# Weight loads and chunk rows moved beside other stages of a two-layer graph kernel, with a projection bias added elsewhere

## The chip, the cores and the metric

One core of a Trainium2 chip. The metric is device microseconds of one execution, as the median over several runs; lower is better. The kernel is one program: five engines (TensorE or PE for matrix products, VectorE or DVE, ScalarE or ACT, GpSimd or POOL, SyncE or SP) each run their own instruction list and meet through semaphores. All data are 32-bit.

## The reference

A graph of 6250 nodes with 256 features and 100000 edges, sorted by destination. Two layers, each a graph attention, a mixer and a feed-forward, with residuals:

```python
xn = _layernorm(x)
x = x + gatv2_twice(xn, edges) + hyperbolic_mixer(xn)
x = x + routed_feed_forward(_layernorm(x))
xn = _layernorm(x)
x = x + elu(gat(xn, edges)) + (taylor_attention(xn) @ Wproj.T + bproj)
x = x + slice_attention(_layernorm(x))
```

In a graph attention every edge gets a logit for each head, the logits are exponentiated and normalised over the edges that end in the same node, and each node sums its sources' rows with these weights. `bproj` is the projection bias that the change moves.

## The kernel before, in words

X, the node features, stays on chip as 50 tiles of 125 nodes. The program is a row of stages. Each is a Python function under `@phase` (L103) with one block of instruction lists, and at its end `close_phase` (L84) puts another block in which POOL clears the stage's semaphores. Blocks end with a barrier over all engines, so that no engine begins a stage before every engine has finished the one before.

In order: **setup** (L156) builds indices from the sorted destinations. SP loads `dsti`, `dstTi`, `srcT` and, once VectorE has zeroed its tiles, the column `rn_i` (L244, the first destination of the next partition), then columns and rows of destinations (L245 to L257) and X (L121, L122). ACT writes zeros over two DRAM buffers (L273, L276 and after) from a zero tile. VectorE casts the indices (L313), counts in a loop of 50 tiles with TensorE (L325 to L333, L402, L404), and has then the first edge of each node, `start_i` (L351). SP writes these to DRAM (L262, L263) and reads them back shifted by one node into `es1_i` (L265), and VectorE goes on with a chain of small operations (L353 to L389). Then **w0** (a `load` stage), **ln0** (norm), **tb0** (`node_tables`, the tables that edges gather from), **bn** (a `load`), **fold_batch_norm** (L644, VectorE and TensorE alternate, POOL has no work), **prepare_mixer** (L3151: zeroes `bd`, loads its blocks and the mixer's constants and the attention vectors `att`, multiplies `bd`), **cr0** (`chunk_rows`, L3184: POOL gathers the first row of each chunk of edges, SP stores them into `edge_rows`), **e0** (`edge_layer`, the mixer of half the nodes beside it), **w1**, **j0** (`join_chunks`), **n0** (`node_groups`), **cr1**, **e1**, **j1**, **n1**, **fw**, **ln1**, **ff** (`routed_feed_forward`), **ln2**, **w2**, **fold_attention**, **tb1**, **w3**, **attention_sums**, **cr2**, **e2** (`edge_layer_heads`, L1199), **w4**, **j2**, **n2**, **w5**, **ln3**, **fold_slices**, **slice_sums**, **w6**, **slice_attention**, **slice_rows**.

A `load` stage (L3001) has SP issue its transfers and wait for all of them, and nothing else in it.

**e2** takes the edges in 100 blocks of 8 chunks of 125. For each block SP loads destination rows and `edge_rows8`, POOL gathers the source rows chunk by chunk (L1261) into one of four buffers, VectorE and TensorE make logits, maxima and weights, and TensorE sums the weighted rows (L1405, which counts up `agg` for each chunk). POOL waits for the whole block that used its buffer before:

```python
for k in range(blocks):
    pool.wait_ge(S["agg"], CB * (k + 1))
    for c in range(CB):
```

Beside this, `AttentionRows` (L2306) does the other attention for two tiles of nodes at a time, a group for every four blocks, its steps placed by hand between the steps of the blocks. Its two one-row matmuls put biases into PSUM by an outer product with ones: L2477 for the queries, L2500 for the projection, ahead of the projection matmuls L2504. VectorE adds the projected rows to X (L2391).

**n2** combines the pieces of each node, five tiles at a time in ten steps. For self loops it ends with an elu: `neg` (L1747) is the negative part, which ACT exponentiates (L1805), and L1748 is max(h, 0) − 1; L1750 adds the two and L1751 adds them to X.

Of the kernel before, what the change touches and what calls it, by code (L numbers as in the profile page):

```python
# [8 lines left out]
ALU = mybir.AluOpType  # L9
ACT = mybir.ActivationFunctionType  # L10
AX = mybir.AxisListType
F32 = mybir.dt.float32
# [6 lines left out]
CB = 8  # L19
# [135 lines left out]
@phase  # L155
def setup(nc, m, a):  # L156
# [21 lines left out]
    m.starts = m.dram("starts", (N + 1, 1), I32)  # L178
# [11 lines left out]
    m.s_zrest = m.lasting_sem("s_zrest")  # L190
    s_ld, s_ldc, s_io, s_mk = m.sem("ix_ld"), m.sem("ix_ldc"), m.sem("ix_io"), m.sem("ix_mk")
    s_q, s_cmp, s_st, s_ii = m.sem("ix_q"), m.sem("ix_cmp"), m.sem("ix_st"), m.sem("ix_ii")
    c_dve, c_pool, s_d12, s_rel = m.sem("ix_dve"), m.sem("ix_pool"), m.sem("ix_d12"), m.sem("ix_rel")
    with ExitStack() as st:
# [18 lines left out]
        es1_i = sb("es1_i", [P, NT], I32)  # L213
# [4 lines left out]
        last = sb("last", [1, 1], I32)  # L218
# [18 lines left out]
        def _(sp):  # L237
# [21 lines left out]

            sp.wait_ge(s_st, 1)  # L260
            with nc.allow_non_contiguous_dma(reason="a column of indices"):
                sp.dma_start(m.starts[0:N].rearrange("(t p) a -> p (t a)", p=P), m.start_i[:]).then_inc(s_ii, 16)  # L262
                sp.dma_start(m.starts[N:N + 1], last[:]).then_inc(s_ii, 16)  # L263
                sp.wait_ge(s_ii, 32)
                sp.dma_start(es1_i[:], m.starts[1:N + 1].rearrange("(t p) a -> p (t a)", p=P)).then_inc(s_ii, 16)  # L265
# [35 lines left out]
        def _(dve):  # L301
            ch = Chain(dve, c_dve)
            dve.memset(last[:], E)
# [4 lines left out]
            ch.link(dve.memset(rn_i[:], 2 * N))  # L308
            dve.memset(zero[:], 0.0).then_inc(s_mk, 1)
# [82 lines left out]
        def _(pe):  # L392
            pe.wait_ge(m.s_const, 2)
            pe.sem_inc(s_q, DEPTH)
            with pe.Fori(0, NT // 2) as i:
                for b in range(2):
# [4 lines left out]
                    for j in range(2):  # L401
# [3 lines left out]
                              ).then_inc(s_q, 1)  # L405

# [5 lines left out]
def norm_stats(nc, m, tag, ball=False):  # L412
# [4 lines left out]
    with ExitStack() as st:  # L417
# [7 lines left out]
        def _(dve):  # L425
# [47 lines left out]
            ch.link(dve.tensor_tensor(m.rfac[:], m.fac[:], m.rstd[:], ALU.mult))  # L473

# [169 lines left out]
def fold_batch_norm(nc, m, wc, bnb, gram, gamma, beta):  # L644
# [5 lines left out]
    with ExitStack() as st:  # L650
# [7 lines left out]
        ps_w = st.enter_context(nc.psum_tensor("bn_pw", [128, 4, 512], F32))  # L658
        block = st.enter_context(nc.Block())

# [2587 lines left out]
```

## Time and profile before

| | us |
|---|---|
| median of 3 runs | 6979.34 (6965.6 to 6991.5) |
| the profiled execution's own time | 6954.57 |
| its span, first to last instruction | 6952.9 |
| mean granted clock of TensorE | 0.749 |

The profiled execution is 24.8 us under the median of the runs. Busy times below are those of the one profiled execution. Times in a timeline count from the span's start. A bracket behind a timeline row, such as [30.54 <-DMA rn_i], is the idle time of that engine before the instruction and what ended it; PEq and the like are an engine's sequencer, which is what a barrier shows as. In a table of windows, "(x120)" counts instructions, PEclk is the clock that the throttle granted to TensorE (1.00 is 2.4 GHz, 0.50 is 1.2 GHz) and DMA share the mean busy share of the 16 DMA engines. A 32-bit matmul runs as two passes and shows as two instructions.

### The profile page before, as it was taken

The numbers are of one execution on the slowest core, as the hardware profiler recorded it, in microseconds if no ns is written. First come the engines' busy times: TensorE is split into PE (matmuls) and PEld (weight loads), VectorE is DVE, ScalarE is ACT, GpSimd is POOL, SyncE is SP. The second block draws the span as 40 slices with busy tenths as digits, with TensorE's granted clock in tenths as the row PEclk, the third lists the DMA queues.
The fourth block names the chain that finished last, engine by engine and source line by source line (L and its number), as shares of the span: only waits on it lengthen the run. The fifth ranks groups of instructions, "written<-read, shape, count | busy, mean of one in ns | idle before, by whom it ended". The sixth has DMA issues, their size and how long they took to land. (4 is left out here: it accounts for less than half of the span.)

```text
span 6952.9 us, 99256 instructions
## 1 busy us (share of the span) xinstructions
PE 4773.0 (69%) x24188; PEld 3533.2 (51%) x24188; DVE 4507.9 (65%) x11166; ACT 1860.4 (27%) x4782; POOL 3419.5 (49%) x2761
## 2 busy tenths in 40 slices
PE   5546666675346676675399578688888888870397
PEld 3436566564245665564278333355555555540256
DVE  5448778786357877775645456566666666657783
ACT  0212222222012222222233122233333333320122
POOL 0358888884678888884200300255555555523000
PEclk9856666666556666665599789788888888885698
DMA  8134444443234444442100100266666666634101
GB/s 263 35 72 107 101 106 104 108 102 69 47 92 104 107 104 107 104 107 47 28 1 1 40 11 0 54 160 157 152 158 158 159 156 157 153 90 101 24 0 43
DMA packets 993549, 641.13 MB, mean 92 GB/s; under 512 B 764242, under 2 KB 904695, under 8 KB 993445
## 3 DMA queue, kind: packets, MB, share of 16 engines
q1 hardware_dynamic: 480293, 260.65, 15.4%
q0 software_dynamic: 198592, 175.45, 12.0%
q10 hardware_dynamic: 314560, 203.84, 11.1%
q8 instruction: 42, 0.69, 0.0%
q14 instruction: 62, 0.51, 0.0%
HBM read 408.11 MB, written 228.59 MB: 92 GB/s over the span
## 5 line engine op out<-in xcount | busy, mean ns | idle before, releaser
L972 POOL DMA_INDIRECT e_gt<-tl,srcT x1600 | 2013.9, 1259 | 498.6 <-issue 484.1
L1261 POOL DMA_INDIRECT e_gt<-th,srcT x800 | 974.9, 1219 | 716.7 <-PE e_po L1405 496.6
L1098 PE MATMUL e_pa<-e_er,e_same 125*125 125x64 f32 x3200 | 516.3, 332 | 107.1 <-DVE e_same L1014 107.1
L1098 PEld LDWEIGHTS e_pa<-e_er,e_same 125*125 125x125 f32 x3200 | 515.0, 252 | 127.4 <-DVE e_same L1014 108.0
L1123 PE MATMUL e_po<-e_vals,e_same 125*125 125x68 f32 x3200 | 537.3, 331 | 0.0
L1405 PE MATMUL e_po<-e_gt,e_same 125*125 125x264 f32 x1600 | 512.1, 453 | 13.9 <-ACT e_out L1442 4.9
L1123 PEld LDWEIGHTS e_po<-e_vals,e_same 125*125 125x125 f32 x3200 | 507.2, 245 | 23.7 <-issue 0.9
L633 POOL DMA_INDIRECT edge_rows<-tb_own,tb_slot x100 | 119.2, 1192 | 782.5 <-issue 701.5
L1166 ACT ACTIVATE e_out<-e_po 125x272 f32<-125x272 f32 x400 | 157.5, 394 | 1102.2 <-PE e_po L1123 1093.4
L1014 DVE TENSOR_SCALAR e_same<-e_dstb,dstT 125x125 f32<-125x125 int32 x1600 | 390.2, 350 | 17.8 <-DMA e_er<-edge_rows 15.7
L1442 ACT ACTIVATE e_out<-e_po 125x264 f32<-125x264 f32 x800 | 308.8, 389 | 341.3 <-PE e_po L1405 322.6
L1405 PEld LDWEIGHTS e_po<-e_gt,e_same 125*125 125x125 f32 x1600 | 279.2, 209 | 214.6 <-ACT e_out L1442 186.4
L2547 ACT ACTIVATE ar_fT<-ar_pf 128x500 f32<-128x500 f32 x400 | 220.2, 585 | 548.2 <-PE ar_pf L2449 547.9
L1107 PE MATMUL e_pt<-ident,e_lg 125*32 125x125 f32 x200 | 69.5, 348 | 427.8 <-DVE e_lg L1029 427.8
L1380 PE MATMUL e_pa<-e_er,e_same 125*125 125x8 f32 x1600 | 225.1, 276 | 130.0 <-issue 109.5
L1380 PEld LDWEIGHTS e_pa<-e_er,e_same 125*125 125x125 f32 x1600 | 222.4, 222 | 153.1 <-issue 144.1
L1624 POOL DMA_INDIRECT n_first<-pieces,start_i x150 | 200.3, 1336 | 168.8 <-DVEq L1740 113.8
L829 PE MATMUL e_mx_pt<-ident,mx_o 125*128 125x125 f32 x200 | 54.8, 429 | 318.0 <-DVE mx_o L778 318.0
L2449 PE MATMUL ar_pf<-ident,ar_feats 125*128 125x125 f32 x1600 | 253.7, 307 | 13.2 <-DVE ar_t L2398 13.2
L1107 PEld LDWEIGHTS e_pt<-ident,e_lg 125*32 125x32 f32 x200 | 24.9, 124 | 457.3 <-issue 457.2
L2449 PEld LDWEIGHTS ar_pf<-ident,ar_feats 125*128 125x128 f32 x1600 | 198.7, 157 | 108.7 <-issue 78.2
L2362 DVE TENSOR_TENSOR ar_feats<-ar_qn,ar_pw 125x512 f32<-125x512 f32 x400 | 250.1, 672 | 0.0
(575 smaller groups left out, 10486.8 us busy)
## 6 DMA issues: line engine op xcount, KB each, us to landing
e_dstb<-in_dst_dram SPq DMA_DIRECT2D x300, 437.5 KB
pieces<-e_out ACTq DMA_DIRECT2D x100, 952.0 KB
pieces<-e_out ACTq DMA_DIRECT2D x200, 252.0 KB
e_er<-edge_rows SPq DMA_DIRECT2D x200, 224.0 KB
e_gt<-tl,srcT POOLq DMA_INDIRECT x1600, 3.0
edge_rows<-zero ACTq DMA_DIRECT2D x25, 1000.0 KB, 21.1
e_dstb<-in_dst_dram SPq DMA_DIRECT2D x300, 50.8 KB
e_gt<-th,srcT POOLq DMA_INDIRECT x800
```

The lines of the kernel that those rows point to most:

```text
L972: pool.indirect_dma_start(out=gt[k % GB][:, c, :], out_offset=None, in_=table, in_offset=bass.IndirectOffsetOnAxis(ap=m.srcT[:, k * CB + c ...
L1014: ins = dve.tensor_scalar(same[x.g][:, c, :], dstb[x.b][:, c, :], m.dstT[:, bass.ds(x.k * CB + c, 1)], None, ALU.is_equal)
L1098: mm = pe.matmul(ps_a[:, c * rw:(c + 1) * rw], same[x.g][:, c, :], er[x.b][:, c, :], start=True, stop=True)
L1123: mm = pe.matmul(ps_o[f % 2][:, c * vw:(c + 1) * vw], same[x.g][:, cc, :], vals[x.b][:, cc, :], start=True, stop=True)
L1261: pool.indirect_dma_start(out=gt[k % GB][:, c, :], out_offset=None, in_=table, in_offset=bass.IndirectOffsetOnAxis(ap=m.srcT[:, k * CB + c ...
L1380: mm = pe.matmul(ps_a[:, c * heads:(c + 1) * heads], same[x.g][:, c, :], er[x.b][:, c, :], start=True, stop=True)
L1405: pe.matmul(ps_o[c % 2][:, 0:vw], same[x.g][:, c, :], gt[x.g][:, c, :], start=True, stop=True).then_inc(S["agg"], 1)
L1442: act.activation(out[x.b][:, c, 0:vw], ps_o[c % 2][:, 0:vw], ACT.Copy).then_inc(S["r"], 1)
L1624: pool.indirect_dma_start(out=first[q % 2][:, j, :], out_offset=None, in_=pieces, in_offset=bass.IndirectOffsetOnAxis(ap=m.start_i[:, q * ...
L2362: dve.tensor_tensor(self.feats[f][:, a].rearrange("p h (s c) -> p h s c", s=4), bass.AP(self.qn, h * KW + 4 * b + 1, [[2 * H1 * KW, P], [K ...
L2449: mm = pe.transpose(self.ps_f[f][:, (h * 2 + a) * P:(h * 2 + a + 1) * P], self.feats[u % 4][:, a, 2 * f + h, :], self.m.ident[0:P, 0:P])
L2547: act.activation(self.fT[f].rearrange("p h a n -> p (h a n)"), self.ps_f[f][:, 0:4 * P], ACT.Copy).then_inc(self.s_ev, 1)
```

## The change: what it does

`load` becomes a class. Its transfers are begun on SP's list in one stage, and a wait stands in the same or a later one:

```diff
-@phase
-def load(nc, m, tag, pairs):
...
+class Load:
+    def __init__(self, nc, m, name, pairs):
+        self.nc, self.sem, self.pairs = nc, m.lasting_sem(name), pairs
+    def begin(self, sp):
+        with self.nc.allow_non_contiguous_dma(reason="columns of weights"):
+            for dst, src in self.pairs:
+                sp.dma_start(dst, src).then_inc(self.sem, 16)
+    def arrived(self, eng):
+        eng.wait_ge(self.sem, 16 * len(self.pairs))
```

All load stages go. w0 now holds the old w0, the two vectors of bn and all that prepare_mixer loaded (22 transfers); it is begun at the end of setup's SP list, behind X, and waited for there. w1, with the second set of attention vectors, is begun at the end of e0's SP list and waited for in j0. fw is begun and waited for in j1, behind that stage's own first load. w2 holds the old w2, w3, w4 and the projection bias as 125 equal rows (`late`); begun in ff, waited for in ln2. The small weights of w5 are begun at the end of e2 and waited for in j2; its large one, `wl`, is begun and waited for in ln3. w6 is begun and waited for in slice_sums, and its last matrix, `w7`, begun in slice_attention, where TensorE waits for it ahead of the last matmuls. The stages get lists of what to begin and what is due:

```diff
+            for x in early:
+                x.begin(sp)
+            for x in early:
+                x.arrived(sp)
```

Setup, beside that (the zero fills wait for the four index loads; the round trip of the starts becomes two matmuls with a shifted identity and a corner row; `bd`, `tiny` and `lnmax` are set here):

```diff
             act.wait_ge(s_mk, 2)
+            act.wait_ge(s_ld, 64)
...
             ch.link(dve.memset(rn_i[:], 2 * N))
+            ch.link(dve.memset(mixer.bd[:], 0.0))
             dve.memset(zero[:], 0.0).then_inc(s_mk, 1)
...
-            dve.tensor_copy(m.start_i[:], es[:]).then_inc(s_st, 1)
-            dve.wait_ge(s_ii, 48)
-            ch.link(dve.tensor_copy(es1[:], es1_i[:]))
+            ch.step(dve.tensor_scalar(corner[:], nio[0:1, :], P - 1.0, None, ALU.is_equal))
+            ch.link(dve.tensor_copy(after[:, 0:NT - 1], es[0:1, 1:NT]))
+            dve.sem_inc(s_st, 1)
+            dve.wait_ge(s_q, DEPTH + NT + 1)
+            ch.link(dve.tensor_copy(es1[:], ps_q[0][:, 0:NT]))
...
+            pe.wait_ge(s_st, 1)
+            pe.matmul(ps_q[0][:, 0:NT], m.ident[0:P, 1:P + 1], es[:], start=True, stop=False)
+            pe.matmul(ps_q[0][:, 0:NT], corner[:], after[:], start=False, stop=True).then_inc(s_q, 1)
```

prepare_mixer goes: its memsets are in setup, its loads in w0, its multiply in fold_batch_norm. cr0 goes into fold_batch_norm and cr2 into attention_sums, on POOL and SP (cr1 stays a stage):

```diff
+        firsts = ChunkRows(nc, m, st, "cr0", table, rows)
         block = st.enter_context(nc.Block())
+        @block.gpsimd
+        def _(pool):
+            firsts.pool(pool)
+        @block.sync
+        def _(sp):
+            firsts.sync(sp)
...
                 dve.tensor_scalar(mub[:, k, :], m.ones[:], gram[:, k, D:D + 1], None, ALU.mult).then_inc(s_mu, 1)
+            ch.link(dve.tensor_tensor(mixer.bd[:], mixer.bd[:], dwc[:].unsqueeze(2).to_broadcast([128, 6, 128]),
+                                      ALU.mult))
```

In e2 POOL waits by chunk, and the projection's bias matmul goes; the bias comes in through n2 (`bias2` is `late`):

```diff
             for k in range(blocks):
-                pool.wait_ge(S["agg"], CB * (k + 1))
                 for c in range(CB):
+                    pool.wait_ge(S["agg"], CB * k + c + 1)
                     pool.indirect_dma_start(out=gt[k % GB][:, c, :], out_offset=None, in_=table,
...
                 pe.wait_ge(self.s_y, 2 * last + 2)
-                pe.matmul(self.ps_y[0:P, 0:2 * D], m.ones[32:33, 0:P], self.rows[32:33, :], start=True, stop=False,
-                          skip_group_check=True)
                 for a in range(2):
                     for j in range(2):
                         mm = pe.matmul(self.ps_y[0:P, a * D:(a + 1) * D], self.y[:, j, a * P:(a + 1) * P],
-                                       self.wproj[:, j, :], start=False, stop=(j == 1), skip_group_check=True)
+                                       self.wproj[:, j, :], start=(j == 0), stop=(j == 1))
...
-                ch.link(dve.tensor_scalar(hs[:], hs[:], 0.0, -1.0, ALU.max, ALU.add))
+                ch.link(dve.scalar_tensor_tensor(hs[:], hs[:], 0.0, bias2[:].unsqueeze(1).to_broadcast([P, TG, width]),
+                                                 ALU.max, ALU.add))
...
+            if self_loops:
+                ch.link(dve.tensor_scalar(bias2[:], bias2[:], -1.0, None, ALU.add))
```

In ff the tile `y_all` goes and the product is evacuated into `xT_all`, whose layout is by pairs of tiles now:

```diff
-                act.activation(y_all[:, 2 * g:2 * g + 2, :], ps_y[g % 2][:], ACT.Copy).then_inc(s_ev, 1)
+                act.activation(xT_all[0:P, g, :, :], ps_y[g % 2][:], ACT.Copy).then_inc(s_ev, 1)
```

## Rows read from the trace of the kernel before

**Rows 1.** The page, part 1: busy time, share of the span, instructions.
```profile
PE 4773.0 (69%) x24188; PEld 3533.2 (51%) x24188; DVE 4507.9 (65%) x11166; ACT 1860.4 (27%) x4782; POOL 3419.5 (49%) x2761
```

**Rows 2.** Windows (length; busy PE, PEld, DVE, ACT, POOL; PEclk, DMA share, GB/s): the seams.
```profile
184.54:193.81 9.27, 0.00 (x0) 0.00 (x0) 0.00 (x0) 0.37 (x1) 0.00 (x0) 0.50 0.38 106
345.69:351.50 5.81, 0.00 (x0) 0.00 (x0) 0.00 (x0) 0.05 (x1) 0.00 (x0) 0.50 0.46 135
379.92:419.20 39.28, 0.00 (x0) 0.00 (x0) 1.75 (x4) 0.00 (x0) 8.11 (x8) 0.50 0.16 37
1708.25:1730.29 22.04, 0.00 (x0) 0.00 (x0) 0.00 (x0) 0.00 (x0) 0.00 (x0) 0.50 0.11 28
3412.63:3425.70 13.07, 0.00 (x0) 0.00 (x0) 0.00 (x0) 0.35 (x1) 0.00 (x0) 0.50 0.67 180
3866.53:3872.70 6.17, 0.00 (x0) 0.00 (x0) 0.00 (x0) 0.00 (x0) 0.00 (x0) 0.50 0.31 85
4013.95:4021.28 7.33, 0.00 (x0) 0.00 (x0) 0.00 (x0) 0.00 (x0) 0.00 (x0) 0.50 0.48 146
4450.07:4464.74 14.67, 0.00 (x0) 0.00 (x0) 0.00 (x0) 0.00 (x0) 8.11 (x8) 0.50 0.07 4
6220.68:6224.27 3.59, 0.00 (x0) 0.00 (x0) 0.00 (x0) 0.00 (x0) 0.00 (x0) 0.50 0.10 36
6495.57:6504.53 8.96, 0.00 (x0) 0.00 (x0) 0.00 (x0) 0.60 (x1) 0.00 (x0) 0.50 0.28 79
6805.63:6814.50 8.87, 0.00 (x0) 0.00 (x1) 0.00 (x0) 0.00 (x0) 0.00 (x0) 0.60 0.52 124
```

**Rows 3.** Timeline (start us, us, engine, line): VectorE in setup.
```profile
33.85 0.58 DVE L313 CAST dst<-dsti 125x800 f32<-125x800 int32 x1 [30.54 <-DMA rn_i<-in_dst_dram]
...
171.59 0.19 DVE L353 CAST es<-es_i 125x50 f32<-125x50 int32 x1 [32.37 <-DMA es_i<-starts]
...
182.86 0.17 DVE L389 CAST rest_i<-dfc 100x8 int32<-100x8 f32 x1
```

**Rows 4.** Windows: the last edge stage and the first edge stage.
```profile
4470.00:6217.00 1747.00, 1508.14 (x7750) 977.55 (x7750) 1109.58 (x2724) 652.15 (x1625) 971.26 (x797) 0.85 0.63 153
420.00:1706.00 1286.00, 862.71 (x4500) 757.82 (x4500) 990.94 (x2649) 364.44 (x976) 1006.95 (x800) 0.65 0.44 102
```

**Rows 5.** Timeline: the end of fold_batch_norm.
```profile
377.58 0.96 DVE L708 TENSOR_TENSOR bnb<-beta,bn_mean 125x768 f32<-125x768 f32 x1
```

**Rows 6.** Windows: setup between the first fill and 140 us.
```profile
3.40:140.00 136.60, 86.95 (x300) 53.38 (x300) 92.72 (x309) 0.00 (x0) 0.00 (x0) 1.00 0.96 331
```

**Rows 7.** Windows: prepare_mixer while the attention vectors land.
```profile
392.00:396.00 4.00, 0.00 (x0) 0.00 (x0) 0.00 (x0) 0.00 (x0) 0.00 (x0) 0.50 0.07 19
```

**Rows 8.** Groups (busy us, mean ns | idle before, releaser) of the last edge stage.
```profile
L2500 PE MATMUL ar_py<-qrow,ones 1*125 1x512 f32 x50 | 47.3, 1046 | 1.0 <-DVE ar_y L2382 1.0
...
L1261 POOL DMA_INDIRECT e_gt<-th,srcT x797 | 971.3, 1219 | 711.0 <-PE e_po L1405 496.6 <-issue 214.4
```

**Rows 9.** Timeline: TensorE around the two one-row matmuls of a group.
```profile
5199.91 2.07 PE L2500 MATMUL ar_py<-qrow,ones 1*125 1x512 f32 x2
...
5201.90 3.78 PE L2504 MATMUL ar_py<-wproj,ar_y 128*125 128x256 f32 x8
...
5318.90 1.12 PE L2477 MATMUL ar_pw<-qrow,ones 1*125 1x512 f32 x2
```

**Rows 10.** Windows: ahead of the bias matmul, and during it.
```profile
5195.00:5198.00 3.00, 1.57 (x19) 1.20 (x12) 2.49 (x5) 1.64 (x4) 2.42 (x2) 1.00 0.52 148
5199.90:5201.90 2.00, 2.00 (x3) 0.49 (x2) 1.90 (x9) 1.07 (x2) 1.70 (x2) 0.50 0.91 222
```

**Rows 11.** Groups of the last node stage on VectorE.
```profile
L1748 DVE TENSOR_SCALAR n_h<-n_h 125x1280 f32<-125x1280 f32 x10 | 10.0, 1005 | 0.0
...
L1750 DVE TENSOR_TENSOR n_h<-n_h,n_neg 125x1280 f32<-125x1280 f32 x10 | 14.9, 1493 | 4.9 <-ACT n_neg L1805 4.9
```

**Rows 12.** Waits (us in total, times, longest) of VectorE, last edge stage.
```profile
DVE e_z L1314 <- DMA e_gt<-th,srcT: 8.6, 2, 4.8
```

More of the change, by code:

```diff
@@ L302, in _ @@
             ch = Chain(dve, c_dve)
-            dve.memset(last[:], E)
+            ch.step(dve.memset(after[:], float(E)))
+            ch.step(dve.memset(mixer.tiny[:], MIN_NORM ** 2))
+            ch.step(dve.memset(mixer.lnmax[:], -log(MAX_ATANH)))
             dve.memset(pvr_i[:, 0:1], -1)
@@ L904, in edge_layer @@
 @phase
-def edge_layer(nc, m, tag, heads, width, table, rows, pieces, att, mixer, tile0=0):
+def edge_layer(nc, m, tag, heads, width, table, rows, pieces, att, mixer, tile0=0, ahead=()):
     hb = CB * heads
@@ L964, in _ @@
                     spray(sp, er[b][:], rows_v[k], s_db[b])
+            for x in ahead:
+                x.begin(sp)
         @block.gpsimd
@@ L1198, in edge_layer_heads @@
 @phase
-def edge_layer_heads(nc, m, tag, heads, width, table, rows, pieces, weights):
+def edge_layer_heads(nc, m, tag, heads, width, table, rows, pieces, weights, ahead=()):
     hb = CB * heads
@@ L1253, in _ @@
                     spray(sp, er[b][:], rows_v[k], s_db[b])
+            for x in ahead:
+                x.begin(sp)
         @block.gpsimd
@@ L1876, in _ @@
                                pattern=[[1, P]], channel_multiplier=-1).then_inc(s_k, 1)
+        @block.sync
+        def _(sp):
+            for x in ahead:
+                x.begin(sp)
         @block.tensor
@@ L2660, in slice_sums, with _ @@
         block = st.enter_context(nc.Block())
+        @block.sync
+        def _(sp):
+            for x in ahead:
+                x.begin(sp)
+            for x in ahead:
+                x.arrived(sp)
         @block.vector
@@ L2814, in slice_attention, with _ @@
         block = st.enter_context(nc.Block())
+        @block.sync
+        def _(sp):
+            late.begin(sp)
         def head(x, h):
@@ L2996, in feed1 @@
[L2996 to L3010 removed]
+                wx = sb3("wx", [128, 2, WS])
@@ new lines, in layers, with __init__, pool, sync @@
+            join_chunks(nc, m, "j2", H1, W1, m.pieces1, m.rest1, due=(w5,))
+            node_groups(nc, m, "n2", H1, W1, m.pieces1, m.rest1, bias, bias2=late, self_loops=(m.th, m.td))
+        feed1(nc, m, a, out, ws)
+class ChunkRows:
+    def __init__(self, nc, m, st, tag, table, rows):
+        self.m, self.table, self.rows = m, table, rows
+        self.s_g, self.s_o = m.gather_sem(f"{tag}_g"), m.sem(f"{tag}_o")
+        self.first = st.enter_context(nc.sbuf_tensor(f"{tag}_first", [CP, CK, table.shape[1]], F32))
+    def pool(self, pool):
+        for k in range(CK):
+            pool.indirect_dma_start(out=self.first[:, k, :], out_offset=None, in_=self.table,
+                                    in_offset=bass.IndirectOffsetOnAxis(ap=self.m.df_i[:, k:k + 1], axis=0)
+                                    ).then_inc(self.s_g, 16)
+    def sync(self, sp):
+        sp.wait_ge(self.s_g, 16 * CK)
+        sp.dma_start(self.rows.rearrange("(k p e) w -> p k e w", k=CK, p=CP)[:, :, 0, :], self.first[:]
+                     ).then_inc(self.s_o, 16)
+        sp.wait_ge(self.s_o, 16)
@@ L3193, in _ @@
         def _(pool):
-            for k in range(CK):
-                pool.indirect_dma_start(out=first[:, k, :], out_offset=None, in_=table,
-                                        in_offset=bass.IndirectOffsetOnAxis(ap=m.df_i[:, k:k + 1], axis=0)
-                                        ).then_inc(s_g, 16)
+            firsts.pool(pool)
         @block.sync
         def _(sp):
-            sp.wait_ge(s_g, 16 * CK)
-            sp.dma_start(rows.rearrange("(k p e) w -> p k e w", k=CK, p=CP)[:, :, 0, :], first[:]).then_inc(s_o, 16)
-            sp.wait_ge(s_o, 16)
+            firsts.sync(sp)
 def layout(z):
@@ L3227, in kernel_program @@
         m.dst = a["dst"]
[L3228 to L3232 removed]
+        resident(m)
+        layers(nc, m, a, out)
 def kernel(**inputs):
```

311 lines of the change are left out of this document (144 added, 167 removed).

## The prediction, made before the changed kernel was seen running

> **What bounds the kernel now.** I read the page's busy shares first, then the timeline at each seam between two stages, then the groups and waits of the long stages. No engine fills the span: the busiest, TensorE, has 69% [rows 1]. So the end is set stage by stage, and what a change is worth is read from the stage it is in. The change touches three kinds of time.
>
> First, the seams. Every stage ends with a barrier of all engines, and between two computing stages there is often a stage that only loads weights or fetches chunk rows. [Rows 2] has one line per such stretch, from its first instruction to the first of the next computing stage. The reader is to see the zeros: TensorE and VectorE do nothing there (but for the bd memset and multiply), and whatever is late, all five engines wait for it. Second, the setup stage, whose VectorE chain begins late and is broken once [rows 3]. Third, the attention beside the last edge stage, where TensorE is busy 1508 of 1747 us [rows 4].
>
> **The seams.** A stage that falls away gives back the length of its stretch, since the next stage's first instruction comes to stand where the load's first stood (barrier and table loads are paid in either case). From [rows 2], in order of time after setup: the two batch-norm vectors 5.81; prepare_mixer with the first chunk rows 39.28; w1 22.04; fw 13.07; w2 6.17; w3 7.33; the chunk rows of the last edge stage 14.67; w4 3.59; w5 8.96; w6 8.87. Sum **129.8 us**. What hides each load afterwards, and what it costs if the cover is gone:
>
> - bd's zeroing goes to setup's VectorE ahead of the zero tile, where the index loads cover it. bd's multiply goes into fold_batch_norm behind the mean broadcasts, where VectorE then waits for TensorE anyway. Without cover the two cost VectorE's 1.75 us of that stretch [rows 2].
> - The first chunk rows go onto POOL and SP in fold_batch_norm. POOL and SP have nothing else queued there. Gathers, store, landing and barrier of the later chunk rows took 14.67 us together [rows 2]; fold_batch_norm runs 27 us, from 351.5 (the end of its load's stretch) to 378.5 [rows 5]. So some 12 us are spare. In attention_sums the cover is longer still.
> - w1 stands at the end of the edge stage's SP queue, behind its last row loads; nothing is queued behind it there, so it goes out while the last blocks are computed, and the wait is at the end of join's SP program. fw stands behind join's own first load, on a queue with nothing after it. w2, merged with w3 and w4, has the whole feed-forward; w5 the end of the last edge stage and join; wl has a norm; w6 has slice_sums; w7 is waited for by TensorE right ahead of the last matmuls of its stage. None took more than 22 us with issue, landing and barrier by its line in [rows 2].
>
> Bounds for the sum: 136 above (the stores also stop delaying their neighbours) and 115 below, if join or bn grows by some us each for the company of the loads.
>
> The row against this: POOL's gathers will run beside VectorE work. In the first edge stage VectorE is busy 991 of 1286 us and 800 gathers cost 1006.95, which is 1.26 each [rows 4], against 1.01 in the stretch where VectorE rests [rows 2]. So company costs at most 0.25 a gather, 2 us for eight, and 12 us are spare. The Trainium skill (SBUF — State Buffer, on who interferes with whom) says that a GpSimd-issued DMA is locked out of descriptor writing while VectorE holds the shared port, and gives 620 ns against 3100 ns; by that, eight gathers would take 17 us more, fold_batch_norm would end some 5 us later, and the sum would be 125. The 1.26 us of this kernel is nearer to the case than that figure, so I stay with the rows.
>
> **Setup and w0.** VectorE's first cast waits 30.54 us for a column of 125 indices [rows 3]: ScalarE's zero fills are let go first and the small load queues behind them. With the fills waiting for the four index loads, I let the cast, now at 33.85, start at 8 to 9 us, an estimate: the column goes out behind the memsets at about 4, and a single small load, w4, took 3.59 with its barrier [rows 2]. That is 25 us earlier. The 32.37 us in which the starts go out to memory and come back [rows 3] become two small matmuls and a copy, some 2 us by my estimate: 30 less. So VectorE's chain, which ended at 183.0, would end at 183.0 − 25 − 30 = 128.
>
> But that is not the end any more. From 3.4 to 140 the 16 DMA engines are 96% busy [rows 6], with zeros, index columns and X; that is 131 us of work, and with the fills let go 5 us later it ends near 142. Behind X, on the same queue, now come the 22 loads of w0. Their price is not shown in that place. From below: their own share of the engines, 9.27 × 0.38 + 5.81 × 0.46 + about 4 in prepare_mixer [rows 2], 10 us, partly under the rest of the zeros: end 148. From above: the loads one after the other as they stood, 9.3 + 5.8 + 20.4, less three fixed landings: 28, end 170. I take 15, because the attention vectors, eight loads of the same 31 KB, drain at 19 GB/s with a DMA share of 0.07, one engine of sixteen [rows 7], for about 12 us, whatever the others do: end at 157. A barrier later, at 158, the norm begins, which began at 193.81: **gain 36 us**, bounds 22 and 45.
>
> **The bias matmul.** In each of 25 groups a matmul of one row (two passes) put the bias in ahead of the projection: 47.3 us in all [rows 8], 2.07 a group where it stands in full [rows 9]. Its other copy, for the queries, takes 1.12 [rows 9] and stays. The difference is the clock: the stretch of the bias matmul has 0.50 granted, the one shortly before 1.00; before it fell TensorE had been busy 1.57 of 3 us [rows 10]. TensorE's waits in this stage are for VectorE and ScalarE results that themselves begin from its own earlier matmuls, so a TensorE that is 2 us ahead is not simply caught by another engine. If the low stretch stays where it is in time, the projection and what follows fill it and only the full-clock price comes back: 25 × 1.12 = 28. If it shrinks with the work, 25 × 2.07 = 52. Without the bound on TensorE, 0. I take **38**.
>
> What it costs elsewhere: in the node stage ten operations go from 1.005 us to the 1.49 of a two-operand one, 4.9 us in all, and the wait behind them for ScalarE is just those 4.9 us [rows 11]; plus one small add at the start, under the first gathers. I take 1, at most 5.
>
> **Waits by chunk.** VectorE waited for these gathers 8.6 us in the whole stage [rows 12], so at most that is won. The price of seven more waits per block is not shown; below POOL's slack, 496.6 us in which it waited for TensorE [rows 8], it costs nothing. I take 0. The product evacuated into xT_all instead of y_all is the same instruction to another address: 0.
>
> **Sum.** 129.8 + 36 + 38 − 1 = 203 us off the profiled execution's 6954.6, so 6752. That execution is 24.8 us below the median of the three runs, 6979.3, and runs of the new kernel should scatter alike, so I say **6775**.
>
> **Rivals.**
> 1. *TensorE is not what sets the end of the last edge stage*: its 2 us a group are spent waiting for VectorE's maxima or ScalarE's evacuation. For: VectorE is busy 64% there with long chains. Against: 86% busy TensorE. Gain 165: 6814. Chance 0.16.
> 2. *The low-clock stretch goes as well*. The projection's eight passes took 3.78 at the low clock [rows 9], half of that at full; with what follows some 2.3 us a group more, 57 in all: 6719. For: it starts just where the bias matmul stood. Against: the same one-row matmul for the queries did not bring it on. Chance 0.08.
> 3. *w0 is late*: X, zeros and w0 share saturated engines, and w0's single-engine loads queue behind X there. Setup ends at 175 or later and the gain is 15 or less: 6797 or more. Chance 0.10.
> 4. *Slower: POOL becomes the bound of the last edge stage.* A gather and its gap take 1.22 + 0.30, eight of them 12.2 us, in a block of 17.5 (1747 over 100). From 0.66 us a wait on, POOL decides; to eat the other 165 us, and the 38, a block must grow by 2.0, which is (17.5 + 2.0) / 8 = 2.44 a gather, 0.92 more than now. For: each gather now starts only on a semaphore that TensorE raises, and no row shows that wait taken eight times a block. Against: the first edge stages keep 1.26 beside as busy a VectorE, and POOL's 496.6 us of slack must be gone first. Above 2.44 it is slower. Chance 0.06, half of it beyond the point where nothing is left.
> That a load does not leave the path is part of 3.
>
> **How the numbers follow.** Forecast 0.60, rivals 0.16, 0.08, 0.10, 0.06. All but the fourth are faster by over 0.5%, 35 us, about what a measurement of this kernel can tell from no change: 0.94. The fourth is split: same 0.03, slower 0.03. The range: unknown costs together at their low ends give 115 + 22 − 5 = 132, or 6847; at their high ends 136 + 45 + 52 = 233, or 6746, and rival 2 reaches 6719. So 6715 to 6845.
>
> **What would show it.** In the new profile: no gap over 2.5 us at the ten seams; the first cast at 8 to 10 us; no gap after start_i; the norm's first statistics at 150 to 168, with SP's w0 loads the last to end before it; first edge stage about 81 us earlier than now; no chunk gather in a stretch of its own but the middle one; the last edge stage 1705 to 1715 us long instead of 1747, its POOL still waiting hundreds of us for TensorE. I am wrong if a seam's gap comes back under another name (a wait for arrival at the end of setup, join or a norm), or if that last edge stage keeps its length.

## The result, and the profile after

The changed kernel takes 6700.7 us (median of 4 runs, 6686.0 to 6705.8) against 6984.2 before: ratio 0.9595, 95% interval 0.9575 to 0.9614, 283 us less. The forecast was 204 us less. The direction and the mechanism of the seams and of setup held; the gain was larger than the range allowed, and the surplus lies in one stage. The two profiled executions differ by 268.5 us (6954.57 to 6686.03). By stretches, each from VectorE's first instruction in one stage to its first in the next:

| stretch | forecast gain, us | measured, us |
|---|---|---|
| setup to the first norm | 36 | 33.1 |
| tables and batch-norm vectors | 5.8 | 6.4 |
| prepare_mixer and first chunk rows | 39.3 | 39.4 |
| w1 | 22.0 | 22.4 |
| fw | 13.1 | 12.0 |
| w2 | 6.2 | 6.1 |
| tables and w3 | 7.3 | 11.6 |
| chunk rows of the last edge stage | 14.7 | 13.9 |
| **last edge stage and w4** | **41.6** | **101.0** |
| join, node stage and w5 | 8.0 | 7.2 |
| slice sums and w6 | 8.9 | 11.8 |
| all others | 0 | 3.8 |
| sum | 203 | 268.7 |

The page of the changed kernel, first line and part 1, answers to [rows 1]:

```profile
span 6684.3 us, 98887 instructions
...
PE 4641.2 (69%) x24142; PEld 3467.3 (52%) x24142; DVE 4500.5 (67%) x11168; ACT 1862.2 (28%) x4782; POOL 3413.6 (51%) x2761
```

TensorE's busy time fell by 132 us although its instructions fell by only 46 of 24188 (the 50 of the bias, which took 47.3 us [rows 8], went; setup's two new matmuls added 4). So the same instructions ran faster somewhere.

The timeline of VectorE at the seams answers to [rows 2]; the bracket at the end of each row is VectorE's idle time ahead of the stage:

```profile
312.04 0.48 DVE L713 TENSOR_SCALAR bn_mub<-ones,gram 128x128 f32<-128x128 f32 x2 [6.88 <-PEq L90]
...
340.80 0.16 DVE L1035 MEMSET e_gate<- 32x126 f32 x1 [1.94 <-PEq L90]
...
1629.33 0.73 DVE L1569 MEMSET j_gate<- 4x801 f32 x1 [1.99 <-PEq L90]
...
3308.86 16.43 DVE L439 BATCH_NORM_STATS2 ln_st<-X  x50 [2.20 <-PEq L90]
...
3749.99 0.69 DVE L3166 TENSOR_TENSOR fa_prod<-wg,wg_att 128x512 f32<-128x512 f32 x1 [1.26 <-PEq L90]
...
3887.13 0.48 DVE L2142 MEMSET as_zero<- 125x512 f32 x1 [7.07 <-PEq L90]
...
4316.92 0.16 DVE L1326 MEMSET e_gate<- 64x126 f32 x1 [2.49 <-PEq L90]
...
5975.23 0.73 DVE L1569 MEMSET j_gate<- 8x801 f32 x1 [3.10 <-PEq L90]
...
6248.04 16.43 DVE L439 BATCH_NORM_STATS2 ln_st<-X  x50 [2.03 <-PEq L90]
```

Where 4 to 39 us stood, a barrier of 1.3 to 3.1 us is left. The two larger idles, 6.88 and 7.07, are the ends of the table stages, where VectorE has finished and POOL's scatters and SP's stores have not. So the sign that was forecast, no gap over 2.5 us, fails at three of the nine, and no load stands in any of them.

The timeline of setup and the first norm answers to [rows 3 and 6]:

```profile
12.90 0.58 DVE L316 CAST dst<-dsti 125x800 f32<-125x800 int32 x1 [8.61 <-DMA rn_i<-in_dst_dram]
...
22.20 2.18 SPq L121 DMA_DIRECT2D X<-in_x_dram  x1
...
24.43 99.69 SPq L122 DMA_DIRECT2D X<-in_x_dram  x1
...
124.15 4.18 SPq L3079 DMA_DIRECT2D wlr<-in_L_gnn_Wl_dram  x1
...
130.57 0.17 DVE L394 CAST rest_i<-dfc 100x8 int32<-100x8 f32 x1
...
143.99 7.13 SPq L3079 DMA_DIRECT2D att<-in_L_gnn_att_dram  x8
...
160.72 16.43 DVE L439 BATCH_NORM_STATS2 ln_st<-X  x50 [29.98 <-PEq L90]
```

The first cast comes at 12.90 instead of 33.85, and the chain ends at 130.57 instead of 183.0; VectorE then waits 30 us. SP's second X transfer holds its queue for 99.69 us, while the zero fills run, and only at 124 can w0 go out. Its last issue ends at 151.1, and the norm begins at 160.72.

The timeline of fold_batch_norm shows the chunk rows under their new cover:

```profile
312.44 0.95 DVE L714 TENSOR_TENSOR bd<-bd,dwc 128x768 f32<-128x768 f32 x1
...
312.82 1.49 POOL L3238 DMA_INDIRECT cr_first<-tr,df_i  x1 [5.47 <-issue]
...
314.61 1.02 POOL L3238 DMA_INDIRECT cr_first<-tr,df_i  x1 [0.30 <-issue]
...
324.95 0.31 SPq L3244 DMA_DIRECT2D edge_rows<-cr_first  x1
```

The first gather, beside the bd multiply, took 1.49 us, the others 1.00 to 1.02 (of these only the last ran beside a VectorE instruction, another two-operand one; the six between ran while VectorE stood idle), and the store goes out at 325 in a stage that ends shortly ahead of 340: the cover holds with some 12 us to spare.

The last edge stage is where the surplus lies. To compare its steady part I take the 24 groups from the first reciprocal of the attention (L2410 before, L2460 after) to the last. Windows of the kernel before and of the changed one (length; busy time of PE, PEld, DVE, ACT, POOL; granted clock; DMA share; GB/s):

```profile
4540.75:6191.80 1651.05, 1435.65 (x7428) 928.45 (x7424) 1061.16 (x2599) 626.06 (x1561) 914.54 (x751) 0.86 0.64 154
```

```profile
4391.38:5947.94 1556.56, 1340.30 (x7380) 884.79 (x7376) 1053.71 (x2599) 626.17 (x1561) 911.07 (x751) 0.89 0.67 163
```

94.5 us are gone, 3.94 a group (68.8 to 64.9 on average), and TensorE's busy time fell by as much, 95.3; its idle time is 9.0 us a group in both. The 48 bias instructions account for some 45 us of that (24/25 of the 47.3 in [rows 8]). The other 50 us are the same 7380 instructions, run at a mean granted clock of 0.89 where the window before has 0.86. Most of it is in the weighted sums; their group in the whole stage, before and after:

```profile
L1405 PE MATMUL e_po<-e_gt,e_same 125*125 125x264 f32 x1600 | 512.1, 453 | 13.9 <-ACT e_out L1442 4.9 <-DVE e_gt L1345 2.1
```

```profile
L1435 PE MATMUL e_po<-e_gt,e_same 125*125 125x264 f32 x1600 | 467.4, 416 | 17.0 <-ACT e_out L1472 5.2 <-DVE e_gt L1375 2.1
...
L1291 POOL DMA_INDIRECT e_gt<-th,srcT x798 | 968.1, 1213 | 618.7 <-PE e_po L1435 434.4 <-issue 184.3
```

and a stretch of the changed kernel's timeline, which answers to [rows 9]:

```profile
5142.46 3.50 PE L2552 MATMUL ar_py<-wproj,ar_y 128*125 128x256 f32 x8
...
5146.17 4.73 PE L1435 MATMUL e_po<-e_gt,e_same 125*125 125x264 f32 x16
```

The projection still falls into a low stretch (3.50 us after 3.78). What got faster is mostly elsewhere. In the changed kernel every group has three low stretches, and before most have; here they are in one group before, then in one group of the changed kernel, each line one stretch in which 0.50 is granted:

```profile
5165.55:5175.79 10.24, 10.24 (x41) 7.03 (x40) 9.19 (x26) 2.78 (x8) 2.50 (x3) 0.50 0.39 100
5199.68:5206.51 6.83, 6.83 (x15) 3.75 (x13) 5.84 (x19) 1.07 (x2) 5.60 (x5) 0.50 0.95 215
5216.75:5220.16 3.41, 3.41 (x19) 1.96 (x17) 3.27 (x13) 0.44 (x1) 2.80 (x3) 0.50 1.00 176
```

```profile
4978.74:4985.57 6.83, 6.45 (x34) 5.29 (x34) 6.19 (x19) 0.44 (x1) 0.10 (x1) 0.50 0.27 55
5012.88:5016.29 3.41, 3.41 (x10) 2.21 (x8) 3.27 (x13) 1.06 (x2) 2.46 (x2) 0.50 1.15 213
5026.53:5029.94 3.41, 3.41 (x17) 1.83 (x16) 3.31 (x13) 0.00 (x0) 2.42 (x2) 0.50 1.04 217
```

The second is the place of the bias matmul and the projection. The first reaches into the group's first sixteen weighted sums before, and ends ahead of them in the changed kernel:

```profile
5171.43 6.27 PE L1405 MATMUL e_po<-e_gt,e_same 125*125 125x264 f32 x16
```

```profile
4985.99 4.72 PE L1435 MATMUL e_po<-e_gt,e_same 125*125 125x264 f32 x16
```

POOL still waits 434 us for TensorE (496.6 before, [rows 8]).

Over the 24 groups, the time at the low level at the three places is, in us a group, by the clock that the traces record (the runs are those of the next section):

| kernel | first | at the bias | third | sum |
|---|---|---|---|---|
| before | 9.0 | 7.8 | 3.1 | 19.9 |
| changed; runs 2 and 12 | 6.8 | 3.4 | 3.4 | 13.7 |
| run 1, bias matmul back | 8.5 | 8.0 | 3.3 | 19.8 |
| run 11, one row there | 8.4 | 8.1 | 3.4 | 19.9 |
| run 5, 128 rows there | 9.0 | 5.6 | 3.0 | 17.5 |
| run 4, stage untouched | 10.1 | 3.4 | 6.1 | 19.6 |
| run 8, stage untouched | 10.1 | 3.6 | 6.3 | 19.9 |

### The profile page after: what moved, and what is told of

It is laid out like the page before. It is cut to its first block and busy times, and to the rows that moved or that the text cites. A ratio compares the mean times of both kernels' runs of the same rounds, so it can differ in the third digit from the quotient of the medians.

```text
span 6684.3 us, 98887 instructions
## 1 busy us (share of the span) xinstructions
PE 4641.2 (69%) x24142; PEld 3467.3 (52%) x24142; DVE 4500.5 (67%) x11168; ACT 1862.2 (28%) x4782; POOL 3413.6 (51%) x2761
## 5 line engine op out<-in xcount | busy, mean ns | idle before, releaser
L1126 PE MATMUL e_pa<-e_er,e_same 125*125 125x64 f32 x3200 | 508.5, 328 | 68.1 <-DVE e_same L1042 68.1
L1435 PE MATMUL e_po<-e_gt,e_same 125*125 125x264 f32 x1600 | 467.4, 416 | 17.0 <-ACT e_out L1472 5.2
L1435 PEld LDWEIGHTS e_po<-e_gt,e_same 125*125 125x125 f32 x1600 | 248.7, 188 | 201.1 <-ACT e_out L1472 181.0
L1054 DVE TENSOR_TENSOR e_z<-e_pa,e_gt 125x512 f32<-125x512 f32 x200 | 136.3, 682 | 191.6 <-DMA e_gt<-tl,srcT 191.2
```

Source lines behind the costliest of these rows:

```text
L1126: mm = pe.matmul(ps_a[:, c * rw:(c + 1) * rw], same[x.g][:, c, :], er[x.b][:, c, :], start=True, stop=True)
L1435: pe.matmul(ps_o[c % 2][:, 0:vw], same[x.g][:, c, :], gt[x.g][:, c, :], start=True, stop=True).then_inc(S["agg"], 1)
```

## The experiments

All are made from the changed kernel unless said otherwise; medians are of four runs, ratios against the kernel before on the same chip. "Stage" is the last edge stage, from VectorE's first instruction in it to join's: 1759 us before with w4, 1756 without it, and 1658 in the changed kernel. The windows shown are the 24 groups, as above.

**1. The bias matmul back.**

```diff
                 pe.wait_ge(self.s_y, 2 * last + 2)
+                pe.matmul(self.ps_y[0:P, 0:2 * D], m.ones[32:33, 0:P], self.rows[32:33, :], start=True, stop=False,
+                          skip_group_check=True)
...
```

(and the node stage as before).

> The changed kernel with the bias matmul put back ahead of the projection (and the node stage as before). The last edge stage took 1756 us before and 1658 after, 97 less, where 38 were predicted for the bias matmul. Theory A (the bias matmul costs its own time and keeps the granted clock low behind it): the stage is back at 1745 to 1756 us and the total some 90 us over the changed kernel. Theory B (the matmul costs its own 28 to 52 us, the waits by chunk gave the rest): the stage is 1690 to 1712 us, the total some 45 us over the changed kernel.

6807.4 us, ratio 0.9756 (0.9731 to 0.9781): 107 over the changed kernel; stage 1754.

```profile
4401.52:6052.23 1650.71, 1435.56 (x7428) 927.50 (x7424) 1057.20 (x2598) 625.99 (x1561) 913.16 (x752) 0.86 0.63 154
```

The stage is the old one within 2 us. Theory A: this one edit carries 96 of the 97. Of the 110 us between the two profiled executions the other 14 lie in other stages, 8 of them in the second edge stage, whose code is the same in both.

**2. The waits by block back.**

```diff
             for k in range(blocks):
+                pool.wait_ge(S["agg"], CB * (k + 1))
                 for c in range(CB):
-                    pool.wait_ge(S["agg"], CB * k + c + 1)
```

> The changed kernel with POOL's gathers in the last edge stage waiting for a whole block again. Theory A (bias matmul and clock): the stage stays at 1655 to 1662 us, the total within 10 us of the changed kernel. Theory B (waits by chunk gave the rest): the stage is 1700 to 1715 us, the total some 50 us over the changed kernel, and POOL waits longer but fewer times (one wait a block).

6692.2 us, ratio 0.9590 (0.9560 to 0.9619); stage 1658. The 24 groups and POOL's gathers:

```profile
4396.11:5952.60 1556.49, 1341.43 (x7380) 885.67 (x7376) 1064.05 (x2599) 626.96 (x1561) 915.96 (x751) 0.89 0.67 163
```

```profile
L1291 POOL DMA_INDIRECT e_gt<-th,srcT x798 | 973.1, 1219 | 617.7 <-PE e_po L1435 402.8 <-issue 214.9
```

The waits by chunk are worth nothing: POOL waited for TensorE 93 times instead of 193, 403 instead of 434 us, and VectorE waited 10.1 us for the gathers in both.

**3. Both back.**

```diff
+                pool.wait_ge(S["agg"], CB * (k + 1))
...
+                pe.matmul(self.ps_y[0:P, 0:2 * D], m.ones[32:33, 0:P], self.rows[32:33, :], start=True, stop=False,
```

> The changed kernel with both edits of the last edge stage undone. Both theories: the stage is back at 1750 to 1760 us, some 97 us over the changed kernel. Less than 1745 would mean that something outside these two edits (addresses, what ran before) shortened the stage.

6808.6 us, ratio 0.9755 (0.9726 to 0.9783); stage 1773, 13 us above the bound given, and the total as in run 1. The two edits hold all of the surplus; this stage has the code of the kernel before, but for the loads begun at its end, and is 17 us longer than there, a first sign that its length is not set by its work alone.

**4. w0 begun in the first norm.**

```diff
-            setup(nc, m, a, (w0,), mixer)
-            norm_stats(nc, m, "ln0", ball=True)
...
+            setup(nc, m, a, (), mixer)
+            norm_stats(nc, m, "ln0", ball=True, begun=(wa, w0), due=(wa,))
...
```

(wa holds the four table weights; the rest is waited for at the end of the table stage.)

> The changed kernel with the w0 loads begun in the first norm instead of at the end of setup; the table weights are waited for in the norm, the rest at the end of the table stage. In the changed kernel VectorE idles 30 us at the end of setup while SP issues and awaits w0. If w0 sets the end of setup, the norm's first statistics come at 132 to 138 us instead of 160.7 and the total falls by 22 to 28 us. If X or the zero fills set it, they come at 145 us or later and the total falls by under 16 us.

The timeline of the end of setup:

```profile
130.39 0.17 DVE L394 CAST rest_i<-dfc 100x8 int32<-100x8 f32 x1
...
132.01 0.41 SPq L3081 DMA_DIRECT2D wlr<-in_L_gnn_Wl_dram  x1
...
137.18 3.04 DVE L439 BATCH_NORM_STATS2 ln_st<-X  x9 [6.62 <-DMA X<-in_x_dram]
```

The statistics begin at 137.18, 23.5 us earlier, then held back by X alone: w0 set the end of setup. But the median is 6701.4, ratio 0.9588 (0.9544 to 0.9632), no gain. The four runs took 6669.6, 6681.9, 6720.9 and 6724.2, and the profiled one is of the longer pair. There the last edge stage, whose code is untouched, took 1706 us:

```profile
4377.59:5982.00 1604.41, 1395.99 (x7380) 932.38 (x7376) 1059.14 (x2599) 627.48 (x1561) 913.24 (x752) 0.85 0.64 159
```

Its groups do not last 64.8 us each, as in the changed kernel, but 66.1, 67.0 and 68.4 in turn, at a clock of 0.85. In the profiled run the 23.5 us are won, and this stage takes 47 more. Run 2, on the same chip, has groups of 64.8, so the chip is not the reason. The two shorter runs have no profile.

**5. A matmul of 128 rows in the place of the bias.**

```diff
                 pe.wait_ge(self.s_y, 2 * last + 2)
+                pe.matmul(self.ps_y[0:P, 0:2 * D], m.ones[:, 0:P], self.wproj.rearrange("p j n -> p (j n)"), start=True,
+                          stop=True, skip_group_check=True)
```

> The changed kernel with a matmul of 128 rows and 512 columns (ones times the projection weights) where the bias matmul of one row stood; its result is overwritten by the projection matmuls behind it. Changed kernel: last edge stage 1658 us, 64.8 a group, mean granted clock 0.895 in its middle; with the one-row matmul back 1754, 68.9, 0.857. Theory C (a matmul of one row is what keeps the clock low): only its time comes back, stage 1685 to 1710 us, clock 0.88 or more. Theory D (any 1 to 2 us of TensorE work at that place does it): stage 1745 to 1765, clock 0.85 to 0.86.

6749.6 us, ratio 0.9675 (0.9659 to 0.9691); stage 1717, between the two theories; groups of 66.4, 66.9 and 68.1 in turn.

```profile
4396.36:6011.19 1614.83, 1397.96 (x7428) 922.73 (x7424) 1054.78 (x2599) 624.48 (x1561) 911.70 (x751) 0.87 0.64 158
```

**6. The one-row matmul of the queries twice.**

```diff
+                pe.matmul(self.ps_w[:], m.ones[0:1, 0:P], self.rows[0:1, :], start=True, stop=True,
+                          skip_group_check=True)
                 pe.matmul(self.ps_w[:], m.ones[0:1, 0:P], self.rows[0:1, :], start=True, stop=False,
```

> The changed kernel with the one-row matmul of the query bias done twice (the first result is overwritten), in a stretch with full granted clock: 25 times 1.12 us. Theory C (a one-row matmul lowers the clock wherever it is): the stage is 1730 us or more and the clock under 0.87. Theory D (the place behind the low-activity stretch matters, not the kind): stage 1680 to 1695, clock 0.885 to 0.9. Theory E (the clock follows a rhythm that any change of the group's length may move): anything from 1686 to 1760, with group lengths that alternate.

6776.2 us, ratio 0.9716 (0.9699 to 0.9732); stage 1742, clock 0.85: theory D falls, and the numbers are within what theories C and E allow. Some 25 us of matmuls cost 84; the groups settle at 65.5 and 71.0 in turn.

```profile
4393.58:6032.55 1638.97, 1427.86 (x7428) 953.29 (x7424) 1055.86 (x2598) 625.88 (x1561) 912.95 (x752) 0.85 0.63 155
```

In a group of 71.0 us:

```profile
5096.74 1.02 PE L2529 MATMUL ar_pw<-qrow,ones 1*125 1x512 f32 x2
5097.68 3.65 PE L2533 MATMUL ar_pw<-wq,ar_xT 128*125 128x256 f32 x8
```

Behind the pair of one-row matmuls the clock falls in all ten groups of 71.0, and the query projection takes 3.65 us; in the other groups it takes 1.99, as in every group of the changed kernel.

**7. No query bias.**

```diff
-                pe.matmul(self.ps_w[:], m.ones[0:1, 0:P], self.rows[0:1, :], start=True, stop=False,
-                          skip_group_check=True)
...
```

> The changed kernel without the one-row matmul of the query bias too; it leaves the query bias of the last attention out. Its own time is 25 times 1.12 = 28 us. If the removal has only its own time: stage 1630 us. Theory C (one-row matmuls lower the clock): under 1620. Theory E (rhythm): the stage can also be longer than 1658, up to 1700, with alternating group lengths and a clock under 0.88.

6690.5 us, ratio 0.9591 (0.9575 to 0.9607); stage 1656. Some 27 us of matmuls less, and the groups last 64.8 us as before; the mean clock fell from 0.89 to 0.87 and took nearly all of it back.

```profile
4399.70:5955.64 1555.94, 1347.04 (x7332) 912.76 (x7328) 1055.35 (x2599) 629.02 (x1561) 911.31 (x751) 0.87 0.66 163
```

Theories with a price per matmul, C among them, fail here. What fits runs 4 to 7 is theory E: the groups take up a rhythm with the clock, and an edit moves the time only where it moves the rhythm. It fits because it asks for little: for run 6 it allowed 1686 to 1760.

**8. Zero fills first.**

```diff
             act.wait_ge(s_mk, 2)
-            act.wait_ge(s_ld, 64)
```

> The changed kernel without ScalarE's wait for the index loads, so that the zero fills are let go first again. Theory F (the order in the queues decides when X and w0 can be issued): the first cast is back at 33 to 36 us, X is issued after 100 instead of 22 us, w0 ends later and the first norm begins at 168 to 176 instead of 160.7. Theory G (the bytes alone set the end of setup): the first norm still begins at 158 to 163 us.

```profile
31.33 0.58 DVE L315 CAST dst<-dsti 125x800 f32<-125x800 int32 x1 [27.05 <-DMA rn_i<-in_dst_dram]
...
103.00 32.75 SPq L122 DMA_DIRECT2D X<-in_x_dram  x1
...
135.80 2.00 SPq L3078 DMA_DIRECT2D wlr<-in_L_gnn_Wl_dram  x1
...
172.79 2.38 DVE L438 BATCH_NORM_STATS2 ln_st<-X  x7 [23.58 <-PEq L90]
```

The first cast is back at 31.33, the second X transfer goes out at 103 instead of 24, w0 at 136 instead of 124, and the norm begins at 172.79, 12.1 us later: theory F, the order in the queues. 6746.4 us, ratio 0.9680 (0.9662 to 0.9698). Of the 57 us between the two profiled executions 12 are setup's; the last edge stage holds 49, with 1707 us and the group lengths of run 4, in code that this edit does not touch (the others give some 3 back).

**9 and 10. TensorE's waits filled with matmuls**, without and with the edit of run 4.

```diff
                 if nxt:
+                    if not isinstance(nxt.k, int) or nxt.k >= 4:
+                        n = {1: 1, 3: 2}.get(pos, 0)
+                        if n:
+                            pe.wait_ge(S["r"], CB * (nxt.k - 2) + 2)
+                        for _ in range(n):
+                            pe.matmul(ps_o[0][:, 0:448], m.ones[:, 0:P],
+                                      att.wproj.rearrange("p j n -> p (j n)")[:, 0:448], start=True, stop=True)
                     spread(nxt)
```

> The changed kernel with matmuls of 128 rows and 448 columns, whose result nobody reads, in the two places of a group where TensorE waits for VectorE's logits (two of them in the wait of 2.96 us, one in the wait of 1.42 us; at full clock each takes about 1.0 us). Theory H (the waits and the 8-column matmuls behind them bring the granted clock down): the clock in the middle of the last edge stage rises from 0.895 to 0.94 or more, the group from 64.8 us to 62 or less, the stage from 1658 to 1590 or less. Theory E (a rhythm, whatever TensorE does): groups stay between 64.8 and 69 us and the stage between 1650 and 1760.

> The same with the w0 loads begun in the first norm. Theory H: no low stretch is left to fall into another rhythm, the last edge stage has the same length as in the run without the w0 edit (within 10 us), and the total is 20 to 26 us below that run. Theory E: the stage differs by 20 us or more between the two, as 1658 and 1706 did for the same code.

Run 9: 6717.1 us, ratio 0.9646 (0.9624 to 0.9667); stage 1682, clock 0.89, groups of 63.9, 65.5 and 67.9.

```profile
4405.11:5986.19 1581.08, 1404.71 (x7524) 910.67 (x7520) 1060.28 (x2598) 625.25 (x1561) 914.40 (x752) 0.89 0.66 161
```

The timeline behind two of the filling matmuls:

```profile
5130.52 1.67 PE L1446 MATMUL e_po<-wproj,ones 128*125 128x448 f32 x4
...
5133.65 1.88 PE L1410 MATMUL e_pa<-e_er,e_same 125*125 125x8 f32 x16 [1.46 <-issue]
...
5139.73 6.26 PE L1435 MATMUL e_po<-e_gt,e_same 125*125 125x264 f32 x16
```

The wait of 2.96 us shrank to 1.46, and the clock fell all the same, now behind the 8-column matmuls: the sixteen weighted-sum matmuls that follow took 6.26 us, against 4.72 at this place of the group in the changed kernel above. But the filling went only so far: TensorE's idle time fell from 9.0 us a group to 7.3. So the numbers put down for theory H, that TensorE's waits bring the clock down, were missed, but the theory is hardly tested. Run 10: 6695.5 us, ratio 0.9619 (0.9598 to 0.9640), 21.5 below run 9, stage 1688: here the 23 us of run 4 do reach the end. That is what theory H had put down for run 10 (stages within 10 us of each other, total 20 to 26 below), and theory E, which wanted 20 us or more between the stages, missed; yet low stretches were left in every group, against what H had said. Run 10 is level with the changed kernel and no better.

**11. A one-row matmul in the place of the bias, overwritten**, the partner of run 5.

```diff
+                pe.matmul(self.ps_y[0:P, 0:2 * D], m.ones[0:1, 0:P], self.rows[0:1, :], start=True, stop=True,
+                          skip_group_check=True)
```

> The changed kernel with a one-row matmul of 512 columns where the bias matmul stood, its result overwritten by the projection: the partner of the run with 128 rows, from which it differs in the rows alone. Stage lengths so far: changed kernel 1658 us, 128 rows there 1717, bias matmul back 1754. If one row costs more than 128 rows at that place: 1745 to 1765 us, groups of 68.5 us or more. If the columns alone count: 1710 to 1725 us, groups of 66.4 to 68.1. If the accumulation onto the bias was what cost: near 1700 with 128 rows still above.

6794.4 us, ratio 0.9765 (0.9749 to 0.9781); stage 1755, groups of 67.3 to 70.3.

```profile
4390.83:6043.93 1653.10, 1437.48 (x7428) 928.13 (x7424) 1056.29 (x2599) 625.12 (x1561) 913.39 (x752) 0.86 0.62 154
```

At this place one row costs 97 us and 128 rows cost 59, for the same columns, as the first of the three cases expected. So the accumulation does not matter. That the rows do is likely and not proven: the same code moved by 48 us in runs 4 and 8. But there the low stretch at this place stayed at 3.4 to 3.6 us, and here it lasts 8.1 with one row and 5.6 with 128 (table above). By run 7 there is no fixed price for a one-row matmul.

**12. The kernel before with the bias moved and nothing else.**

```diff
-                pe.matmul(self.ps_y[0:P, 0:2 * D], m.ones[32:33, 0:P], self.rows[32:33, :], start=True, stop=False,
-                          skip_group_check=True)
...
-                ch.link(dve.tensor_scalar(hs[:], hs[:], 0.0, -1.0, ALU.max, ALU.add))
+                ch.link(dve.scalar_tensor_tensor(hs[:], hs[:], 0.0, bias2[:].unsqueeze(1).to_broadcast([P, TG, width]),
+                                                 ALU.max, ALU.add))
...
```

> The kernel before with nothing but the bias moved: no bias matmul, the bias added in the node stage. If this edit alone made the 97 us in any surroundings: last edge stage 1655 to 1665 us, all other stages as before within 5 us each, total some 97 us below the kernel before, ratio 0.985 to 0.988. If the group's rhythm depends on what ran before: groups of 66.1 to 68.4 us, the stage 1700 to 1715 us, total some 47 us below, ratio 0.992 to 0.995. By the matmul's own time alone, as predicted: 38 us, ratio 0.9945.

6871.6 us, ratio 0.9881 (0.9858 to 0.9903), 88 below; the stage 1665 with its load, groups of 64.8 and 64.9.

```profile
4540.42:6096.88 1556.46, 1341.46 (x7380) 885.83 (x7376) 1063.75 (x2599) 626.42 (x1561) 914.93 (x751) 0.89 0.67 163
```

The edit alone makes the whole difference in the old surroundings too, in the profiled run. Two runs took 6857 and 6859 us and two 6884 and 6886; the profile is of the shorter pair.

## Why the prediction was wrong, point by point

**The seams: right.** 129.8 us were forecast and, without w4, which the table counts to the edge stage, 131 us stand in the table against 125. The largest departures, +4.3 at the tables with w3 and +2.9 at the slice sums, are within what a stretch does from run to run: the first of the two took 137.1 in the changed kernel and 135.0 to 139.5 in the runs made from it. The rule on the shared port was weighed at 17 us for eight gathers; they took 8.55 in all, 0.44 more than alone, and all of it at the first, the only one beside the bd multiply. This is hardly a test: the Trainium skill (SBUF — State Buffer, "A bandwidth-pool intuition that's wrong") gives its figure for a VectorE copy. Here no copy ran beside a gather, and a two-operand instruction beside two of the eight only.

**Setup: right, partly by luck.** The gain was 33.1 for 36. X landed at 137 where 142 was put (run 4 shows the norm waiting for it), and w0 cost 22 behind it where 15 was put; the two errors nearly cancel, and the end, near 159, was inside the bounds of 148 to 170. The first cast came at 12.9, not 8 to 9. Run 8 gives the wait for the index loads 12.1 us of the 33.

**The waits by chunk and the moved bias in the node stage: right.** Run 2 shows 0 us. The ten operations cost 1483 ns instead of 1005 each, hidden to within the 7.2 of the table against 8.0.

**The bias matmul: the step that failed.** The text took 38 us, "25 × 2.07 = 52" as the upper end if the low stretch "shrinks with the work" (above the 47.3 us that [rows 8] have for all of these matmuls), and gave the case in which the clock recovers as well, +57 us, a chance of 0.08. Measured are 97 (96 in run 1, 95 in run 12): 45 for the instructions and some 50 because the others ran at a higher granted clock, with 13.7 us a group at the low level for 19.9. So rival 2 is right in kind, and near in size: its 6719 is 18 us from the median, while the range, to 6715, stopped 14 us short of it. In place it is not: it took its 2.3 us a group from the projection and what follows, but the eight passes of the projection went from 3.78 to 3.50 us only, and most of the rest came from the weighted sums: the first sixteen of a group went from 5.7 to 4.7 us on average, the sixteen behind the projection from 5.2 to 4.7. The argument against it was that the query's one-row matmul "did not bring it on". That was true of that group of the trace and proved nothing: run 6 shows that a second such matmul at that place costs 84 us, more than three times its time, and that the clock falls behind the pair in every second group. The error was to price TensorE work at the clock of its own stretch, as if the stretches stood still while the group around them became shorter. The 97 are no fixed price either: without the bias matmul the stage took 1658 us in the changed kernel and 1706 to 1707 in runs 4 and 8, so in those surroundings, if the stage with the bias matmul stays at 1756, the edit is worth about half (an estimate).

Why the rhythm is what it is stays open. Shown is that the clock in this stage falls at nearly the same places of every group, that group lengths settle at a constant 64.8 or in cycles (65.5 and 71.0; 66.1, 67.0 and 68.4) or, with a one-row matmul at the place of the bias, go up and down between 67 and 70.5 (kernel before, runs 1, 3, 11), that this is moved by work inside the group (runs 1, 5, 6, 11), and that the same code can fall into either of two (changed kernel and run 2 against runs 4 and 8). What sets the choice was not found. Whether the clock would hold if all of TensorE's waits were filled was not tried.

The other rivals: rival 1 fell (TensorE's busy time and the stage fell together, and its idle time stayed at 9.0 us a group). Rival 3 fell, w0 was 7 us dearer but X 5 earlier. Rival 4 fell: POOL kept 434 us of slack.

## What to carry to other kernels

A stage that only loads costs all engines its whole length; its first instruction to the next stage's first is the price, and here it could be read off the trace to within some 4 us a seam. Where one engine's granted clock rises and falls inside a repeating group, do not price a removed instruction by its own rows: give the range the case in which the remaining instructions change clock, and test it by removing that instruction alone, in more than one surrounding. A gain of 20 us upstream can vanish from the total if such a stage lies behind it (run 4, not run 10); compare stage lengths, not totals.

## What the runs showed of the hardware that was not expected

- Taking 1.1 us a group out of TensorE's work changed nothing (run 7: 64.8 us a group at clock 0.87 for 0.89), and adding 1.0 us added 3.4 (run 6). The Trainium skill (TensorE: Matmul & The Clock Gate, HAM oscillation) tells of loops in which a wait lowers the clock in every turn; the rows agree that the clock falls in every turn (three times a group, next point), but filling 1.7 of the 9.0 us in which TensorE idles in a group with 128-row matmuls (run 9) did not end it.
- The clock fell three times in each group of the changed kernel: the first time inside a wait of 2.96 us, the others 2 to 3 us after waits of 1.43 and 0.65 us, behind the 8-column matmuls that follow them.
- At one place 512 columns of one row cost 97 us in 25 groups and the same columns of 128 rows 59 (runs 11 and 5); the low stretch there lasted 8.1 and 5.6 us a group, and 3.4 with neither.
- SP's own DMA instruction blocked: while the zero fills ran, one X transfer held SP's queue for 99.69 us, and what was queued behind it, w0 here, went out only then.
